# First expert layer: the gates' weights spread by 128-row products in place of 64-row ones

### What does this kernel compute?

```python
logits = jnp.einsum('btd,ed->bte', x, gate_w)
_, idx = jax.lax.top_k(logits + lb_bias, K)                 # K = 2 of E = 8
w = jax.nn.sigmoid(jnp.take_along_axis(logits, idx, axis=-1))
w = w / (jnp.sum(w, axis=-1, keepdims=True) + 1e-06)
we = jnp.einsum('nke,nk->ne', onehot, wf)                   # one weight per token and expert
hidden = jnp.square(jax.nn.relu(jnp.einsum('nd,ehd->neh', xf, w1)))
expert_out = jnp.einsum('neh,edh->ned', hidden, w2)
moe_out = jnp.einsum('ned,ne->nd', expert_out, we)
shared = jnp.square(jax.nn.relu(x @ cfc.T)) @ cproj.T       # a ninth, ungated expert
return moe_out + shared
```

### What was edited?

The padded tile gets 128 columns per token tile in place of 64, so that `spread` gives 128 rows, of which the last 64 are zero like the unused ones before. The products that pick an expert's weight then run over all 128 rows of `expsel` (whose last 64 rows are already zero) and of `wspread`, which takes all partitions of `tF`. The padded tile is no longer a tile of its own: it is the first 512 columns of `route`. As `onehot` overwrites these, it gets an edge in `steps()` (after group 1's `spread`) and one more wait on DVE (for both `spread` products).

```diff
-        spots = chain([("onehot", g)], gate, *[("back", 0, CH + TILES - 1)] * g)
+        spots = chain([("onehot", g)], gate, ("spread", G - 1), *[("back", 0, CH + TILES - 1)] * g)
...
-        wpad = sb("wpad", [P, T, 64], F16)
...
-        wspread = [tF[0:64, g, 0:GT // 2].bitcast(F16) for g in range(G)]
+        wspread = [tF[:, g, 0:GT // 2].bitcast(F16) for g in range(G)]
...
+        wpad = route[:, 0:T * P].rearrange("p (t k) -> p t k", t=T)
...
-            nc.gpsimd.memset(wpad[:], 0.0).then_inc(wpad_zero, 1)
+            nc.gpsimd.memset(wpad, 0.0).then_inc(wpad_zero, 1)
...
-                        mm = nc.tensor.matmul(o[0:64, t * P:(t + 1) * P], wpad[:, t, :], identb[:], start=True, stop=True)
+                        mm = nc.tensor.matmul(o[:, t * P:(t + 1) * P], wpad[:, t, :], identb[:], start=True, stop=True)
...
-                        mm = nc.tensor.matmul(ps[bank[e][1]][:], expsel[0:64, x_:x_ + 1].broadcast_to([64, P]),
+                        mm = nc.tensor.matmul(ps[bank[e][1]][:], expsel[:, x_:x_ + 1].broadcast_to([P, P]),
                                               wspread[g], start=True, stop=True)
...
-                    nc.scalar.copy(wspread[e[1]], src[0:64, :]).then_inc(spread_ready, 1)
+                    nc.scalar.copy(wspread[e[1]], src[:]).then_inc(spread_ready, 1)
...
                     dve.wait_ge(in_slots, 16)
+                    dve.wait_ge(spread_mm, G)
```

### What does the profiler show before the change?

The page is one execution under the profiler, slowest core; times in us unless marked ns, Lnnn a source line. Parts: engine busy times, 40 slices in busy tenths (PEclk is TensorE's granted clock), DMA queues, the critical chain, the costliest instruction groups (busy, mean ns, idle before and its releaser), DMA issues.

```text
span 325.9 us, 7477 instructions
## 1 busy us (share of the span) xinstructions
PE 288.5 (89%) x2845; PEld 207.0 (64%) x2845; DVE 227.1 (70%) x641; ACT 175.5 (54%) x360; POOL 104.2 (32%) x109
## 2 busy tenths in 40 slices
PE   4598985887999978999999999776899999889994
PEld 4555663746566644565656676544666999569993
DVE  4769777898475389727478253879579996886533
ACT  3573743443478635483735867233963669535551
POOL 5930649393542011000001000112122666242631
PEclk9899998596999999999999999999999999999999
DMA  7700352423300000000000000000003120040121
GB/s 239 278 0 3 99 173 59 159 95 101 97 11 31 0 2 0 0 3 3 2 0 2 0 2 3 0 3 0 2 0 143 55 99 2 3 194 2 57 78 32
DMA packets 6634, 16.54 MB, mean 51 GB/s; under 512 B 708, under 2 KB 3016, under 8 KB 6600
## 3 DMA queue, kind: packets, MB, share of 16 engines
q1 hardware_dynamic: 6600, 16.08, 14.3%
HBM read 10.83 MB, written 0.52 MB: 35 GB/s over the span
## 4 chain that ended last, share of the span: by engine, by line
PE 65%; DVE 21%; POOL 5%; ACT 3%; issue 3%; DMA 1%; POOLq 0%; SPq 0%; DVEq 0%; ACTq 0%
PE ps L801 7%; PE ps L803 7%; PE ps L802 7%; PE ps L1037 6%; PE ps L984 4%; DVE MX L1405 3%; PE ps L955 3%; PE ps L953 3%; PE ps L956 2%; PE ps L874 2%; PE ps L862 2%; PE ps L1099 2%; PE ps L943 2%; PE ps L1129 2%; PE ps L863 2%
## 5 line engine op out<-in xcount | busy, mean ns | idle before, releaser
L1405 DVE TENSOR_REDUCE MX<-ps 128x8 f32<-128x512 f32 (+2 forms) x80 | 49.7, 680 | 13.4 <-PE ps L904 8.7
L1187 ACT ACTIVATE room<-ps 128x384 f32<-128x384 f32 (+1 forms) x96 | 46.2, 537 | 23.4 <-PE ps L956 15.3
L750 POOL TENSOR_SCALAR rstd<-mv 128x4 f32<-128x4 f32 x14 | 3.8, 272 | 134.1 <-DVE mv L1363 134.0
L773 POOL TENSOR_TENSOR wl<-wraw,wh 128x512 f16<-128x512 f32 (+1 forms) x30 | 35.6, 1215 | 31.7 <-DVE wh L1296 31.7
L664 POOL TENSOR_TENSOR room<-room 128x512 f16<-128x512 f32 x28 | 32.8, 1176 | 39.2 <-ACT room L1231 39.1
L812 PE MATMUL ps<-cst 128*128 128x128 f32 x142 | 25.0, 310 | 5.2 <-DMA cst<-in_const 4.2
L1037 PE MATMUL ps<-wd,room 128*128 128x128 f32 x144 | 23.3, 317 | 3.8 <-DVE room L1564 3.8
L812 PEld LDWEIGHTS ps<-cst 128*128 128x128 f32 x142 | 21.0, 216 | 8.2 <-DMA cst<-in_const 4.2
L1577 DVE TENSOR_TENSOR room<-ps,hr 128x512 f32<-128x512 f32 x28 | 19.1, 686 | 10.1 <-ACT hr L1225 8.8
L1037 PEld LDWEIGHTS ps<-wd,room 128*128 128x128 f32 x144 | 20.6, 222 | 6.5 <-DVE room L1564 4.4
L1231 ACT CAST room<-room 128x512 f16<-128x512 f32 x28 | 17.1, 618 | 11.7 <-DVE room L1577 11.5
(11 more groups left out here) (238 smaller groups left out, 836.7 us busy)
## 6 DMA issues: line engine op xcount, KB each, us to landing
wraw<-in_weights SPq DMA_DIRECT2D x8, 768.0 KB, 4.1
wraw<-wh SPq DMA_DIRECT2D x6, 384.0 KB, 2.9
wraw<-wl SPq DMA_DIRECT2D x6, 384.0 KB, 3.6
wraw<-in_weights SPq DMA_DIRECT2D x2, 576.0 KB, 7.3
rowb<-in_rows SPq DMA_DIRECT2D x1, 708.0 KB, 4.8
wd<-in_down SPq DMA_DIRECT2D x1, 576.0 KB, 7.4
X<-in_x SPq DMA_DIRECT2D x2, 256.0 KB, 4.4
picks<-in_spread SPq DMA_DIRECT2D x1, 512.0 KB, 5.7
```

What stands on the lines that cost most here:

```text
L773: nc.gpsimd.tensor_tensor(wl[:, cols], wraw[:, i % 2, first:end], wh[:, cols], ALU.subtract).then_inc(w_ready, 1)
L1187: nc.scalar.activation(probabilities(a, b, u), src[:, 0:width], ACT.Exp, scale=SCALE[a]).then_inc(pr_ready, 1)
L1405: nc.vector.tensor_reduce(o, src[:].rearrange("p (h k) -> p h k", h=heads), AX_X, ALU.max).then_inc(max_read, 1)
```

### How fast was the old version?

| | |
|---|---|
| median of three runs | 326.61 us |
| the profiled execution's own time | 327.92 us |
| its span, first to last instruction | 325.9 us |
| busy: PE, PE weight loads, DVE, ACT, POOL | 288.5, 207.0, 227.1, 175.5, 104.2 us |
| shares of the chain that ended last | PE 65%, DVE 21%, POOL 5%, ACT 3%, issue 3% |
| mean granted TensorE clock | 0.967 |

### What was expected?

PE was taken to bound the stretch from 75.65 to 115.1 us; 2.4 + 0.14 = 2.54 us, less PE's waits for DVE, left 1.93, less 0.05 about 1.9: 326.6 - 1.9 = 324.7 us, range 323.6 to 326.6.

### Faster or slower?

The kernel now needs 0.51% less time.

The changed kernel takes 324.6 us (median of 12 runs, 323.8 to 326.12) against 326.57 us (12 runs, 325.36 to 327.9): a ratio of 0.9949, interval 0.9927 to 0.9971, so 0.9 to 2.4 us faster. The forecast was 324.7 us.

A forecast was written before the change was run, and what follows sets the result against it.

The forecast's parts named there:

- The number of rows, 0.20 us per product: PE's picking products: 64 rows between products of 128 cost 0.10 us going in, 0.11 coming out, taken as 0.20.
- The rival of types or repeated column: Picking products: the extra time isn't the rows', their steps stay and only `spread` gains 0.1: 326.5 us; chance 0.10.
- 2.4 us plus the products of `spread`, 2.54 in all: PE's stretch behind its stop: 12 picking products at 0.20 us, plus 0.14 at group 1's `spread`.
- Wider weight loads at nothing: Loads for `spread`, 128 columns instead of 64: no cost, where the skill page's rule would give 0.21 us in all.
- What hides at once: ACT's wider copy costs nothing, POOL's longer memset (at most 0.31 us) is covered, DVE's new wait 0.05, order unchanged.
- The wait at group 1's first gated `down0`: PE, coming 1.54 us earlier, waits there 0.47 us for a DVE result that moves by only 0.94.
- The whole DVE train moves by 0.94 only: DVE's instructions ahead of group 1's first gated `down0` move with PE's `stack k2`, 0.94 us earlier.
- The second wait, 0.14 us at the stack: Where PE takes the projected queries (112.29 us): it waits 0.14 us for DVE, leaving 1.93 of the gain.
- The sum, 1.9 us: Whole kernel: 1.93 left after the waits, less 0.05 for DVE's new wait, about 1.9 us faster.
- The faster clock rival: Behind PE's stop the clock rises earlier, say 3 us, giving 1.5 more: 323.2 us; chance 0.07.
- The slower clock rival: A longer PE stop makes timed executions lose their clock behind it, 3.3 us lost, 1.9 gained: 328.0 us; chance 0.07.

The follow-up runs named there:

- e1: Changed kernel with the picking products and ACT's copy back at 64 rows, the wider products of `spread` kept: 326.7 us, ratio 1.0 to the kernel before.
- e5: Kernel before with 20 zero products in PE's stop (clock held) and DVE's `kblocks 2` copies moved behind group 1's `nat k1`: 324.78 us, 0.9945.
- e8: e6 with the last weight piece's rounding on DVE and its POOL half also moved later: 322.42 us, 0.9847 to the kernel before.
- e6: Changed kernel with 26 zero products in PE's stop (clock held) and DVE's `kblocks 2` copies moved behind group 1's `nat k1`: 323.43 us, 0.988.
- e11: Changed kernel with the products of `spread` back at 64 columns, the picking products kept at 128 rows: 325.4 us, 0.9942 to the kernel before.
- e7: Changed kernel as it is, run again as a second sample: 325.26 us, 0.9948 to the kernel before.
- e12: e1 run a second time: 326.47 us, 0.9982 to the kernel before.
- e4: Changed kernel with DVE's `kblocks 2` copies moved from ahead of group 0's `add0` to behind group 1's `nat k1`: 324.05 us, 0.9921 to the kernel before.
- e10: Kernel before with only DVE's `kblocks 2` copies moved behind group 1's `nat k1`: 327.28 us, 1.0006 to the kernel before.
- e9: Kernel before, unchanged, run once more for its clock: 326.7 us.
- e3: Changed kernel with 26 zero products in PE's stop, so that the clock is held: 325.21 us, 0.9953 to the kernel before.

### Why was the prediction right?

- **The number of rows, 0.20 us per product: right.** The steps are 0.22 and 0.22 in the changed kernel and 0.31 and 0.32 in e1, which differs in the rows alone. The rival of types or repeated column is out.
- **2.4 us plus the products of `spread`, 2.54 in all: the right products, but a term is missing.** The steps at the twelve picking products give 2.37 us between e5 and e8, as reckoned. The f32 products behind seven of them give another 0.7, which I had at nothing. That the stretches differ by 2.75 and 2.5 us (e8 and e6 against e5), close to 2.54, is partly luck: small new waits take back about what that term gives. Of `spread`: 0.57 to 0.43 us at half clock, 0.14 less, where I had reckoned up to 0.29 at half clock and counted half of it; by that count it is worth 0.07 here. e11, without it, is no slower by more than can be measured.
- **Wider weight loads at nothing: right.** The 119 ns that I compared is a median over four loads at full clock and four at half clock. In e5 and e8 all eight are at full clock, first with 64 columns, then with 128:

```profile
L1022 PEld LDWEIGHTS ps<-identb,wpad x8: 106/110/110, 65.4 to 77.1; 128*64 128x64 f16 x8
```

```profile
L1030 PEld LDWEIGHTS ps<-identb,route x8: 98/98/100, 64.9 to 77.1; 128*128 128x128 f16 x8
```

Twice the columns load no slower here. The page "TensorE: Matmul & The Clock Gate" of the Trainium skill, whose section "LDWEIGHTS (loading the stationary operand)" lets a load's time go with its columns, is not borne out by these loads.
- **What hides at once: right.** The memset takes 0.53 us, POOL then still idles 3.06 us, and its first layer norm instruction starts at 8.39 (8.50). DVE's one-hot starts 0.09 us ahead of the end of the instruction before it, as in the earlier trace rows; the order of every engine is unchanged.
- **The wait at group 1's first gated `down0`: the right place, half the size.** I reckoned 0.47 us; it is 1.09, 0.95 (e7) and 0.90 (e11). The step that failed is that "The whole DVE train moves by 0.94 only", with PE's earlier `stack k2`: its start did, its end didn't. The copies start 13.90 us behind PE's first gated `down0` and 14.94 in e12, 1.04 earlier. But the train holds an instruction that doesn't move with PE, the rounding of the last weight piece, which now waits for its DMA (0.34 us, 0.20 in e7); POOL's work behind that rounding falls on the copies, and they grew from 2.33 to 2.98 us (2.84 in e7). That the wait is these copies' is shown by e4 (it is gone) and e10 (no gain without the change).
- **The second wait, 0.14 us at the stack: about right.** In the changed kernel the stack starts 0.30 us after the product ahead of it (108.15 to 108.45), where it was 0.09. A third wait, 0.15 us at a `down0` of group 0, I hadn't seen.
- **The sum, 1.9 us: within what was measured (0.9 to 2.4), but by errors that in part offset each other.** The steps gained were undersized (some 0.7 us at the f32 products) and the waits too: 0.61 us reckoned, while between e12 and the changed kernel the waits and what follows them come to 2.0. Those two stretches, with an equal low clock, differ by 1.3 us, to which `spread` adds its 0.1; that is 0.5 less than forecast, and the measurement (1.7 us by either ratio, 0.7 either way) can't tell the two apart. That the first median came within 0.1 us of 324.7 is luck; the second was 325.26.
- **The faster clock rival: seen in the profiles, not in the medians.** I had left the low clock behind the stop at 6.5 us. In the changed kernel's profiles it ends 3.1 and 3.4 us after PE resumes (77.8 and 79.6). But e1 and e12 have the short low clock too, with stretches of 37.83 and 37.81 us against 39.2 to 39.5, and they are hardly faster than the kernel before. A profile is one execution, and between executions the low clock moves, at 14 to 19 us and at 52 to 65 us too. The timed runs each record their mean granted clock: it is 0.976 on average in both samples of the changed kernel (21 runs), and 0.976 in the 83 runs of the kernel before. So over a whole execution the changed kernel is not at the low clock for less time. The profiled execution before, at 0.967, was one with much low clock, which goes with its 1.3 us above the median.
- **The slower clock rival: out.** The stop grew to 4.47 us, more than the 4.3 I expected, and the low clock behind it didn't grow.

### What carries over to other kernels?

A product of few rows in a run of full ones was not cheaper here, it was dearer by 0.20 us, and by 0.30 ahead of f32 products: look at the distance of starts before and after it, at the start of the weight loads, and at the products behind it, and pad with zeros where that costs nothing. When PE gets faster, follow what each of its waits is fed by back to something that doesn't move with PE; a DMA or another engine's long copy in the feeder's queue takes the gain back, and moving that copy to where its engine idles (1.24 us of the stretch here) is part of the same edit. A fall of the clock that one execution shows at one place is not yet a gain to be had there: compare the mean granted clock of many runs. Two improvements ahead of one late handover don't add up.

### What did the runs show of the hardware that was not expected?

- **The weights of a 64-row product, and those of the product behind it, are loaded only when their own product starts** (82.73 and 83.05 us before), while with 128 rows they are loaded beside the product ahead (79.70 and 79.91 in the changed kernel). The 64-row products of e1 show it again.
- **Four DVE copies of 32 partitions and 1024 f16 elements take 1.70 us alone** (e4), 2.33 to 2.42 with some POOL subtraction beside them (before, e1) and up to 4.04 with most of them beside it (e3). The chain of the changed kernel shows the third at 0.42 us alone, and 1.30 us from the second's start to the third's (89.49 to 90.79):

```profile
88.66 0.81 DVE KBX L1348
89.48 0.01 issue
89.49 0.63 DVE KBX L1348
90.12 0.67 issue
90.79 0.42 DVE KBX L1348
```

- **The low clock behind the stop came in two lengths.** The clock fell and rose again after 6.8 us in the three profiles of before, e9 and e10, and after 3.4 us in all six of the changed kernel, e1, e4, e7, e11 and e12. PE's stop was 3.4 to 3.7 us in the first three and 4.15 to 4.8 in the others. Neither the wider products of `spread` (e11 has none) nor the wider picking products (e1 and e12 have none) are needed for the short one. The longer stop is in all six, but whether it is the cause was not tried. The moment of the fall differs as well: in the three it came 0.30, 0.69 and 0.81 us before PE resumed, in the six between 0.35 us before and 0.41 us after.
